# Gated depthwise convolution: column-half matmuls, and one 128-partition operation each for the gating and the addition

**Trace summary.** How to read it: one execution, slowest core, us unless ns; L and a number is a source line. 1 busy time by engine, 2 the same in 40 slices (tenths; PEclk the granted TensorE clock), 3 DMA queues, 4 the chain that set the end, 5 groups by cost and what they waited for, 6 DMA issues and landing times. The chain is left out here.

```text
span 9735.9 us, 278506 instructions
## 1 busy us (share of the span) xinstructions
PE 8668.7 (89%) x90448; PEld 7442.7 (76%) x90448; DVE 8065.4 (83%) x15330; ACT 6284.0 (65%) x14899; POOL 3161.5 (32%) x2652
## 2 busy tenths in 40 slices
PE   7999999999999999999999999999995888888887
PEld 6777777777777777777777777777774888888886
DVE  7888888888888888888888888888885888888887
ACT  5666666666666666666666666666664766666665
POOL 1211111111111111111111111111211888888887
PEclk9999999999999999999999999999997878878877
DMA  3222222222222222222222222222224677777775
GB/s 118 73 68 69 66 67 68 69 69 69 68 69 68 68 68 68 69 68 69 68 69 65 68 68 69 69 69 69 71 59 127 132 156 153 161 152 163 150 160 127
DMA packets 1096951, 870.81 MB, mean 89 GB/s; under 512 B 958886, under 2 KB 981977, under 8 KB 1091845
## 3 DMA queue, kind: packets, MB, share of 16 engines
q1 hardware_dynamic: 1092868, 850.63, 36.3%
q0 software_dynamic: 3584, 13.69, 0.4%
HBM read 509.56 MB, written 355.49 MB: 89 GB/s over the span
## 5 line engine op out<-in xcount | busy, mean ns | idle before, releaser
L420 POOL TENSOR_TENSOR t_sb<-t_sb,mx 113x441 f32<-113x441 f32 (+1 forms) x1536 | 1275.9, 844 | 5666.5 <-DVE mx L664 5666.5
L1103 POOL TENSOR_TENSOR y_img<-gated_z,y_img 64x448 f32<-64x448 f32 x1024 | 1830.6, 1788 | 428.5 <-DVE gated_z L1125 380.4
L1072 ACT ACTIVATE z<-y_img,rows 128x116 f32<-128x116 f32 x3072 | 1509.7, 573 | 700.1 <-DVE gated_z L1125 659.7
L1094 PE MATMUL bank<-z,band 128*128 128x112 f32 x6144 | 1465.6, 327 | 436.8 <-DVE gated_z L1125 319.9
L487 ACT ACTIVATE p<-t_sb 113x294 f32<-113x294 f32 (+1 forms) x1536 | 645.9, 420 | 1544.8 <-POOL t_sb L420 1532.3
L1094 PEld LDWEIGHTS bank<-z,band 128*128 128x128 f32 x6144 | 1168.9, 237 | 488.2 <-DVE gated_z L1125 386.7
L1095 PE MATMUL bank<-z,band 128*128 128x112 f32 x6144 | 1405.6, 317 | 0.0
L801 PE MATMUL ps_scores<-k_sb,q_sb 96*49 96x147 f32 x16384 | 1305.0, 300 | 112.4 <-issue 111.0
L1125 DVE SCALAR_TENSOR_TENSOR gated_z<-bank,small,z 64x448 f32<-64x448 f32 x1536 | 1049.4, 683 | 333.3 <-PE bank L1095 290.6
L801 PEld LDWEIGHTS ps_scores<-k_sb,q_sb 96*49 96x49 f32 x16384 | 1026.6, 128 | 210.8 <-issue 206.6
L1095 PEld LDWEIGHTS bank<-z,band 128*128 128x128 f32 x6144 | 1153.2, 233 | 0.0
(11 more groups left out here) (94 smaller groups left out, 15549.5 us busy)
## 6 DMA issues: line engine op xcount, KB each, us to landing
y_img<-y_patch SPq DMA_DIRECT2D x128, 1392.0 KB, 22.3
out<-y_img SPq DMA_DIRECT2D x512, 294.0 KB
xres<-in_x SPq DMA_DIRECT2D x485, 252.0 KB
xin<-in_x SPq DMA_DIRECT2D x470, 252.0 KB
y_patch<-y_strip SPq DMA_DIRECT2D x1152, 70.9 KB
y_patch<-y_strip SPq DMA_DIRECT2D x384, 73.5 KB
y_patch<-y_strip SPq DMA_DIRECT2D x288, 60.8 KB
xres<-in_x SPq DMA_DIRECT2D x485, 34.1 KB
```

The source lines that it names most:

```text
L420: nc.gpsimd.tensor_tensor(t_sb[0:PAIRP, p0:p1], t_sb[0:PAIRP, p0:p1], mx[0:PAIRP, p0:p1].unsqueeze(3).broadcast_to([PAIRP, p1 - p0, NH, TOK]),
L1072: zz = nc.scalar.activation(z[g % 3][:, i, :], img[:, c, :], ACT.Identity, bias=rows[u][:, 2, c:c + 1], scale=rows[u][:, 1, c:c + 1])
L1094: nc.tensor.matmul(o, band[:, 0, CG * g + i, :], z[g % 3][:, i, 0:OUTB], start=True, stop=False)
L1103: engine.tensor_tensor(part, v[g % 3][rows_, :, :], part, ALU.add).then_inc(done, 1)
```

**Old kernel.**

| | before |
|---|---|
| time, median of 3 runs | 9740.2 us (9736.26 to 9746.37) |
| span of the profiled execution (the nearest of the timed runs is 9736.26 us) | 9735.9 us |
| TensorE matmul busy | 8668.7 us (89%) |
| VectorE busy | 8065.4 us (83%) |
| ScalarE busy | 6284.0 us (65%) |
| GpSimd busy | 3161.5 us (32%) |
| mean granted TensorE clock, whole span | 0.934 of 2.4 GHz |

**Computes.**

```python
x = x + window_attention(group_norm(x))          # layer 0
z = group_norm(x)                                 # layer 1
conv = conv5x5_depthwise(z, kernel)               # 'SAME', 96 channels
gate = conv * alpha + bias
x = x + (gate * z + z)
```

**Change tried.** A channel's convolution becomes four matmuls in place of two: each has 64 output partitions, in one half of the array's columns. The two halves are given the block range of PSUM that their z has, 0 to 111 and 4 to 115 of 116. PSUM, z, the product and `y_img` then agree in their blocks on all partitions, and gating and addition are one operation over 128 partitions by 4 x 116 elements each. The few blocks that no matmul writes hold zeros of the set-up, and what is added there is in halo blocks that are not stored. All semaphore counts follow.

```diff
-            v = [... nc.sbuf_tensor(f"gated_z{u}", [128, CG, OUTB], F32) ... for u in range(3)]
+            v = [... nc.sbuf_tensor(f"gated_z{u}", [128, CG, BLK], F32) ... for u in range(3)]
...
             HALVES = ((slice(64, 128), 0), (slice(0, 64), NWB))
...
# TensorE, for each group g
                             for i in range(CG):
-                                o = conv_bank(g)[:, OUTB * i:OUTB * i + OUTB]
-                                nc.tensor.matmul(o, band[:, 0, CG * g + i, :], z[g % 3][:, i, 0:OUTB], start=True, stop=False)
-                                mm = nc.tensor.matmul(o, band[:, 1, CG * g + i, :], z[g % 3][:, i, NWB:NWB + OUTB], start=False, stop=True)
+                                for block, first in ((0, True), (1, False)):
+                                    for rows_, b0 in HALVES:
+                                        mm = nc.tensor.matmul(conv_bank(g)[rows_, BLK * i + b0:BLK * i + b0 + OUTB],
+                                                              band[:, block, CG * g + i, rows_],
+                                                              z[g % 3][:, i, NWB * block:NWB * block + OUTB],
+                                                              start=first, stop=not first)
...
# addition, on VectorE or GpSimd
-                img = y_img[u][:, :].rearrange("p (b c) -> p c b", c=C)
-                for rows_, b0 in HALVES:
-                    part = img[rows_, CG * g:CG * g + CG, b0:b0 + OUTB]
-                    engine.tensor_tensor(part, v[g % 3][rows_, :, :], part, ALU.add).then_inc(done, 1)
+                part = y_img[u][:, :].rearrange("p (b c) -> p c b", c=C)[:, CG * g:CG * g + CG, :]
+                engine.tensor_tensor(part, v[g % 3][:, :, :], part, ALU.add).then_inc(done, 1)
...
# gating, on VectorE
-                            for rows_, b0 in HALVES:
-                                nc.vector.scalar_tensor_tensor(
-                                    v[g % 3][rows_, :, :], conv_bank(g)[rows_, 0:CG * OUTB].rearrange("p (c b) -> p c b", c=CG),
-                                    gate_one[rows_, :], z[g % 3][rows_, :, b0:b0 + OUTB], ALU.add, ALU.mult).then_inc(gated, 1)
+                            nc.vector.scalar_tensor_tensor(
+                                v[g % 3][:, :, :], conv_bank(g)[:, 0:CG * BLK].rearrange("p (c b) -> p c b", c=CG),
+                                gate_one[:, :], z[g % 3][:, :, :], ALU.add, ALU.mult).then_inc(gated, 1)
```

More of the change, by code:

```diff
@@ L983, in attention_then_conv @@
             z = [phase_c.enter_context(nc.sbuf_tensor(f"z{u}", [128, CG, BLK], F32)) for u in range(3)]
-            v = [phase_c.enter_context(nc.sbuf_tensor(f"gated_z{u}", [128, CG, OUTB], F32)) for u in range(3)]
+            v = [phase_c.enter_context(nc.sbuf_tensor(f"gated_z{u}", [128, CG, BLK], F32)) for u in range(3)]
             POOL_ADDS = [g for g in range(NCG) if g % 3]
@@ L1037, in finish @@
                 def finish(n, u):
-                    sp.wait_ge(added_dve, 1 + len(DVE_ADDS) * 2 * (n + 1))
-                    sp.wait_ge(added_pool, 2 + len(POOL_ADDS) * 2 * (n + 1))
+                    sp.wait_ge(added_dve, 1 + len(DVE_ADDS) * (n + 1))
+                    sp.wait_ge(added_pool, 2 + len(POOL_ADDS) * (n + 1))
                     for r in range(PR):
@@ L1067, in step @@
                     for g in range(NCG):
-                        act.wait_ge(gated, 2 * BANKS + 2 * (NCG * n + g - 2))
+                        act.wait_ge(gated, BANKS + NCG * n + g - 2)
                         for i in range(CG):
@@ L1090, in _ @@
                             pe.wait_ge(z_ready, NCG * n + g + 1)
-                            pe.wait_ge(gated, 2 * (NCG * n + g) + 2)
+                            pe.wait_ge(gated, NCG * n + g + 1)
                             for i in range(CG):
-                                o = conv_bank(g)[:, OUTB * i:OUTB * i + OUTB]
-                                nc.tensor.matmul(o, band[:, 0, CG * g + i, :], z[g % 3][:, i, 0:OUTB], start=True, stop=False)
-                                mm = nc.tensor.matmul(o, band[:, 1, CG * g + i, :], z[g % 3][:, i, NWB:NWB + OUTB], start=False, stop=True)
+                                for block, first in ((0, True), (1, False)):
[4 more added lines that the diff above has]
+                                                              start=first, stop=not first)
                             mm.then_inc(conv_done, 1)
             def add_group(engine, u, g, done):
-                img = y_img[u][:, :].rearrange("p (b c) -> p c b", c=C)
-                for rows_, b0 in HALVES:
-                    part = img[rows_, CG * g:CG * g + CG, b0:b0 + OUTB]
-                    engine.tensor_tensor(part, v[g % 3][rows_, :, :], part, ALU.add).then_inc(done, 1)
+                part = y_img[u][:, :].rearrange("p (b c) -> p c b", c=C)[:, CG * g:CG * g + CG, :]
+                engine.tensor_tensor(part, v[g % 3][:, :, :], part, ALU.add).then_inc(done, 1)
             @block.vector
@@ L1112, in _ @@
                 for g in range(BANKS):
-                    nc.vector.memset(conv_bank(g)[:, :], 0.0).then_inc(gated, 2)
+                    nc.vector.memset(conv_bank(g)[:, :], 0.0).then_inc(gated, 1)
                 with dve.Fori(0, NI // 2) as k:
@@ L1120, in _ @@
                             if g % 3:
-                                dve.wait_ge(added_pool, 2 + 2 * (len(POOL_ADDS) * n + len([q for q in POOL_ADDS if q <= g - 3])))
+                                dve.wait_ge(added_pool, 2 + len(POOL_ADDS) * n + len([q for q in POOL_ADDS if q <= g - 3]))
                             else:
-                                dve.wait_ge(added_dve, 1 + 2 * (len(DVE_ADDS) * n + len([q for q in DVE_ADDS if q <= g - 3])))
-                            for rows_, b0 in HALVES:
-                                nc.vector.scalar_tensor_tensor(
-                                    v[g % 3][rows_, :, :], conv_bank(g)[rows_, 0:CG * OUTB].rearrange("p (c b) -> p c b", c=CG),
-                                    gate_one[rows_, :], z[g % 3][rows_, :, b0:b0 + OUTB], ALU.add, ALU.mult).then_inc(gated, 1)
+                                dve.wait_ge(added_dve, 1 + len(DVE_ADDS) * n + len([q for q in DVE_ADDS if q <= g - 3]))
+                            nc.vector.scalar_tensor_tensor(
+                                v[g % 3][:, :, :], conv_bank(g)[:, 0:CG * BLK].rearrange("p (c b) -> p c b", c=CG),
+                                gate_one[:, :], z[g % 3][:, :, :], ALU.add, ALU.mult).then_inc(gated, 1)
                             if g - 1 in DVE_ADDS:
-                                dve.wait_ge(gated, 2 * BANKS + 2 * (NCG * n + g))
+                                dve.wait_ge(gated, BANKS + NCG * n + g)
                                 add_group(nc.vector, u, g - 1, added_dve)
@@ L1140, in _ @@
                         for g in POOL_ADDS:
-                            pool.wait_ge(gated, 2 * BANKS + 2 * (NCG * n + g + 1))
+                            pool.wait_ge(gated, BANKS + NCG * n + g + 1)
                             add_group(nc.gpsimd, u, g, added_pool)
```

**After the run.** The kernel now needs 2.8% less time.

| | before | after |
|---|---|---|
| time, median | 9742.3 us (4 runs, 9736.3 to 9746.4) | 9472.9 us (4 runs, 9455.7 to 9482.5) |
| ratio to before, 95% interval | | 0.9718 (0.9704 to 0.9732) |
| span of the profiled execution | 9735.9 us | 9480.6 us |
| mean distance of two store sequences (30 intervals) | 68.2 us | 60.3 us |

The kernel became 269 us faster; 380 us were forecast. The distances between the store sequences account for 30 x 8.0 = 240 of the 255 us between the two spans.

The account below looks back on a forecast made before the run. Store and load of a buffer were to bound phase C: two images cost 54 us of computation with drain plus 54 us of transfers, estimated at 56 us an image, 380 us less over 31 images; 9360 us, range 9220 to 9510.

Parts of the forecast that it names:

- 380 us were forecast: Whole kernel: 12.3 us less an image in phase C, over 31 images 380 us.
- its sum: Phase C: two images cost about 54 us of computation with drain plus 54 us of transfers; 56 us an image likeliest.
- gating and addition run as one operation over 128 partitions instead of two over 64: Phase C vector stages: halved, if time goes by elements a partition; VectorE and GpSimd then need about 1.25 us a group each.
- the column halves cost no time on the array: TensorE, phase C: twice the matmuls cost nothing if halves run at the same time, as in phase B; 1.9 us a group.
- The rival that they run one after the other: TensorE, phase C: halves in sequence, 3.8 us a group, 91 us an image, about 10470 us; slower in all 0.08.
- the next limit is the transfer of an image, not an engine: Phase C: DMA comes next, store then load of a buffer some 54 us; ScalarE and TensorE allow about 47 us an image.
- The 50 us of transfers an image: DMA, phase C: a share of 0.74 of 68 us is 50 us of transfers an image.
- the pace of an image: Phase C: 56 us an image likeliest, 12.3 us less than before; 51 us if transfers overlap better.
- 54 us of computation and 54 us of store and load: Phase C: two images cost one computation with its drain, about 54 us, plus 54 us of transfers of a buffer.
- some allowance: Phase C: the estimate of 56 us an image, set beside 54 us plus 54 us for two images; no reason given.
- a full clock: TensorE, phase C: from a mean clock of 0.80 to full clock, needing 2.39 x 0.80 = 1.9 us a group.
- The milder rival of the forecast: TensorE, phase C: stays at half clock, 3.4 us at most in part of the groups, eating much gain; no own chance.

**Why the prediction was right, and what its sum missed.**

**The main cause, shown.** The kernel became faster because gating and addition run as one operation over 128 partitions instead of two over 64. A gating takes 701 ns for 128 x 464 elements where it took 683 ns for 64 x 448, so its work is nearly halved; the same holds for GpSimd's addition (1.89 us for one, 1.79 us for each of two). With these merged operations alone, and full-width matmuls as before (which leaves the outputs of the partitions 0 to 63 in the wrong blocks), the kernel took 9357 us against 9750 us on the same chip. With the column-half matmuls alone and the vector operations left in two it took 9719 us, a gain of 0.3%, with TensorE waiting 113 us for instructions. The halves are mainly what makes the merging possible.

**Right: the column halves cost no time on the array.** That two matmuls into the two column halves run at the same time had been read from another phase of the kernel, 0.54 ns a column against 0.95 at full width. It holds for 128-row, 64-output matmuls too: a group of four channels took 1.81 us of TensorE in halves (with TensorE's loop cut to one image) and 1.99 us at full width. The rival that they run one after the other, for 3.8 us a group and 10470 us in all, is out.

**Right: the next limit is the transfer of an image, not an engine.** After the change ScalarE waits 397 us for loads, where it waited 40 us in the window read of the kernel before (7500 to 9600 us). When half of the stores were left out (with the shorter TensorE loop), the time fell by a further 249 us, from 9349 to 9100 us, and ScalarE became 96% busy. The 50 us of transfers an image that were forecast held as well: with the shorter loop the DMA share was 0.90 of 55.7 us. The line of ScalarE's wait before:

```profile
ACT z L1072 <- DMA y_img<-y_patch: 40.2, 20, 30.6
```

**Mis-sized: the pace of an image.** It was set at 56 us, 12.3 us less than before, from 54 us of computation and 54 us of store and load for two images and some allowance. The mean came to 60.3 us, 8.0 us less than before. Averaged over the images, computation with its drain (from ScalarE's first instruction of an image to the start of its stores) took 56.6 us, and store and load (from there to ScalarE's next image in that buffer) 63.9 us.

**The term that was left out: instructions.** The sum said that twice the matmul instructions cost nothing if they overlap on the array. But the body of TensorE's loop, two images, grew from 1536 to 3072 matmul and weight-load instructions, and from then on it was fetched again in every iteration: 223 instruction packets in phase C, where 7 had moved before. Most of this was hidden, but 50 times TensorE stood still until shortly after such a packet had landed (1.3 to 1.8 us), 139 us together, up to 6.3 us at a time, and each such wait in the last groups of an image put off its stores and with them the loads behind them. With one image in TensorE's loop, the same matmuls in the same order, the page counted 296 instruction packets, as before the change, and the kernel took 9349 us at 55.7 us an image: the 56 us and the 9360 us of the forecast. The merged operations with full-width matmuls, whose loop covers two images in 1536 instructions, had 293 packets and took 9357 us: what counts is the number of instructions in the body, not the number of images. So the forecast came out for a kernel whose loop stays as small as it was, and the 124 us between 9473 and 9349 us are the price of the longer loop. It is partly luck that it came out so closely: with the one-image loop computation took 51.6 us and not 54, store and load 60.2 us and not 54, and the allowance of 4 us in two images, for which the forecast gave no reason, made up the difference.

The Trainium skill, "Runtime: NRT & Kernel Launch", section "Instruction fetch mechanics", gives TensorE an instruction memory of 2048 instructions, filled in blocks of 256. The traces agree: the body of 1536 instructions is below that size and moved 7 packets in phase C, the one of 3072 is above it and moved 223. The same section of the Trainium skill calls the crossing of a block mostly hidden. With 50 waits for 223 packets that is so for about three in four.

Which ones are not hidden can be read from the times of the packets: 107 of the 223 instruction packets travelled while packets of an image's load into `y_img` were under way, and all 50 waits belong to these; of the other 116, most of them beside stores alone, none was followed by a wait. An instruction packet took 1.37 us (median) beside loads and 0.94 us otherwise. That the loads are what delays the instructions is thus likely, but no run takes the loads away.

**The clock.** The forecast saw TensorE at a full clock once the vector stages no longer held it. In phase C the granted clock rose from 0.80 to 0.88 and not to 1.00: after an idle gap of 14.3 us at the start of an image TensorE came back at 0.50 (1.2 GHz), and after waits for instructions of 2.2 and 2.0 us the windows of 5 us just behind them had 0.69 and 0.67. The milder rival of the forecast, TensorE at half clock in a part of the groups, is thus seen in part. Without the instruction waits the clock was 0.91, and without half of the stores as well 0.98. The low clock followed the waits and is probably a part of their price; how much of it was not separated.

**What to carry to other kernels.**

Before an operation is split into more instructions, count the instructions of the engine's loop body, not only their time on the engine: here 3072 in place of 1536 cost 124 us, and rolling the loop to one image gave them back. Waits that the profile calls "issue" in the middle of a group, together with more packets on the instruction queue, are the mark of it; here they came only while large loads were under way. When a compute stage is halved, work out the chain of store and load of each buffer next, including what delays the start of the store; here it was the limit at 56 us an image, and with half of the stores left out ScalarE, 96% busy, was next at 48 us.

**Not expected of the hardware.**

- VectorE's addition became shorter, not longer: 1075 ns for 128 x 464 elements, where each of two took 1586 ns for 64 x 448 (1613 ns in the kernel with the column halves alone). Before, it ran beside back-to-back additions of GpSimd. After, it starts ahead of GpSimd's (in all 131 cases from 8000 to 9000 us), and it is GpSimd's that is stretched. In this part of the timeline after the change the first addition of GpSimd starts 0.17 us behind VectorE's and takes 2.22 us, the second has no VectorE addition beside it and takes 1.44 us:

```profile
8480.10 1.05 DVE L1106 TENSOR_TENSOR y_img<-gated_z,y_img 128x464 f32<-128x464 f32 x1
8480.27 2.22 POOL L1106 TENSOR_TENSOR y_img<-gated_z,y_img 128x464 f32<-128x464 f32 x1 [6.21 <-DVE gated_z L1127]
8482.31 0.70 DVE L1127 SCALAR_TENSOR_TENSOR gated_z<-bank,small,z 128x464 f32<-128x464 f32 x1 [1.16 <-PE bank L1097]
8483.09 1.44 POOL L1106 TENSOR_TENSOR y_img<-gated_z,y_img 128x464 f32<-128x464 f32 x1 [0.60 <-DVE gated_z L1127]
```

  The Trainium skill, "SBUF — State Buffer", section "SBUF: two separate sides", says that the two engines share a port pair that the first to start holds for its whole instruction, for VectorE operations with two SBUF inputs beside a GpSimd operation that reads SBUF. These rows agree, and so does the kernel before in the same 1000 us: the 58 VectorE additions that started with no GpSimd addition under way took 1.03 us on average, the 177 that started beside one 1.77 us. Their line in the kernel before is `L1103 DVE TENSOR_TENSOR y_img<-gated_z,y_img 64x448 f32<-64x448 f32 x236 | 374.2, 1586 | 7.4`. No run here isolates it.
- Two column-half matmuls took 9% less of TensorE's time than one of full width (1.81 against 1.99 us a group), with twice the instructions.
